# Graph attention with residual norm: VectorE moves the scores of 6 steps in 24 out of PSUM with the mask added

**Profile.** The page is one execution under the profiler, slowest core; times in us unless marked ns, Lnnn a source line. Parts: engine busy times, 40 slices in busy tenths (PEclk is TensorE's granted clock), DMA queues, the critical chain, the costliest instruction groups (busy, mean ns, idle before and its releaser), DMA issues.

```text
span 1254.8 us, 17294 instructions
## 1 busy us (share of the span) xinstructions
PE 1138.2 (91%) x6178; PEld 400.1 (32%) x6256; DVE 806.7 (64%) x1883; ACT 1075.9 (86%) x907; POOL 353.9 (28%) x482
## 2 busy tenths in 40 slices
PE   2768999989999999989999899999999899999984
PEld 1122333323333233323333233333333233333321
DVE  6846766766866666857667668667668566777500
ACT  1047899999999899998999899998999989999995
POOL 3041331331322413324313413224133233131221
PEclk9999999999999999999999999999999999999997
DMA  5780654516806267324746168052664146333000
GB/s 146 202 241 18 123 134 124 155 25 130 232 21 165 43 143 199 66 106 89 172 124 156 25 130 234 18 165 54 170 160 94 65 94 175 116 61 56 7 13 4
DMA packets 216741, 139.83 MB, mean 111 GB/s; under 512 B 197360, under 2 KB 198512, under 8 KB 216656
## 3 DMA queue, kind: packets, MB, share of 16 engines
q1 hardware_dynamic: 214112, 137.44, 43.7%
q10 hardware_dynamic: 2544, 1.29, 0.5%
HBM read 78.28 MB, written 3.07 MB: 65 GB/s over the span
## 4 chain that ended last, share of the span: by engine, by line
PE 74%; DVE 15%; ACT 6%; issue 3%; POOL 1%; SPq 1%; DMA 0%; DVEq 0%; ACTq 0%; POOLq 0%
PE turn L697 20%; PE attended L722 17%; PE scores L754 17%; PE scores L752 15%; DVE masked_out L537 8%; ACT exps L495 3%; ACT exps L474 2%; DVE masked_out L524 2%; DVE rest L573 1%; DVE masked_out L546 1%; PE turn L657 1%; PE turn L691 1%; ACT part L460 1%; PE turn L665 1%; PE turn L686 1%
## 5 line engine op out<-in xcount | busy, mean ns | idle before, releaser
L495 ACT ACTIVATE exps<-scores 128x1024 f32<-128x1024 f32 (+3 forms) x576 | 567.8, 1009 | 142.7 <-PE scores L754 137.7
L537 DVE CUSTOM_DVE_ANT_0 masked_out<-turn,mask 128x1024 bf16<-128x1024 f32 (+1 forms) x368 | 449.8, 1222 | 238.6 <-PE turn L697 230.6
L474 ACT ACTIVATE exps<-exps 128x2048 f32<-128x2048 f32 (+3 forms) x288 | 539.8, 1875 | 0.0
L754 PE MATMUL scores<-q_stack,k_stack 108*128 108x512 bf16 (+3 forms) x1152 | 432.4, 375 | 9.4 <-DMA q_stack<-shift_rows 4.1
L752 PE MATMUL scores<-mask_t,eye_b 128*128 128x512 bf16 (+3 forms) x1074 | 403.6, 376 | 7.7 <-ACT exps L495 7.7
L697 PE MATMUL turn<-k_stack,q_stack 96*128 96x512 bf16 (+1 forms) x1128 | 361.5, 385 | 44.8 <-DVE halves L537 16.2
L722 PE MATMUL attended<-exps,values 128*32 128x512 f32 (+3 forms) x2304 | 303.6, 599 | 3.0 <-ACT exps L474 3.0
L546 DVE CUSTOM_DVE_ANT_0 masked_out<-turn,mask 128x476 bf16<-128x476 f32 (+1 forms) x368 | 238.8, 649 | 46.2 <-PE turn L697 43.2
L697 PEld LDWEIGHTS turn<-k_stack,q_stack 96*128 96x128 bf16 (+1 forms) x1128 | 97.2, 100 | 338.6 <-DVE halves L537 120.0
L752 PEld LDWEIGHTS scores<-mask_t,eye_b 128*128 128x128 bf16 (+1 forms) x1152 | 115.6, 100 | 186.5 <-ACT exps L495 42.2
L754 PEld LDWEIGHTS scores<-q_stack,k_stack 108*128 108x128 bf16 (+1 forms) x1152 | 115.6, 100 | 116.6 <-issue 0.8
(11 more groups left out here) (58 smaller groups left out, 370.5 us busy)
## 6 DMA issues: line engine op xcount, KB each, us to landing
adj_in<-in_adj_dram SPq DMA_DIRECT2D x88, 750.0 KB, 5.7
q_stack<-part SPq DMA_DIRECT2D x180, 46.9 KB, 2.3
k_stack<-part SPq DMA_DIRECT2D x180, 46.9 KB, 2.2
adj_in<-in_adj_dram SPq DMA_DIRECT2D x8, 468.8 KB
x_in<-in_x_dram SPq DMA_DIRECT2D x8, 352.0 KB
residual<-in_x_dram SPq DMA_DIRECT2D x16, 128.0 KB
out_dram<-normed SPq DMA_DIRECT2D x16, 128.0 KB
mask_t<-mask SPq DMA_TRANSPOSE x96, 4.2
```

The costliest lines, as they stand in the source:

```text
L474: act.activation(both, both, ACT.Exp, scale=SCALE).then_inc(probs_ready, 1)
L495: act.activation(exps[m, g % EXPS, :, 0:width(k)], scores[m, g % 2, :, 0:width(k)], ACT.Prelu, alpha=SLOPE).then_inc(leaky_done, 1)
L537: ve.tensor_tensor_reduce(out=masked_out[n, 0, 0:2 * CHUNK], in0=wide[n, :, :].rearrange("n b m -> n (b m)"), in1=mask[n, k % 2, t, 0:2 * ...
L754: last = pe.matmul(into, k_stack[:, p, h, m0:m0 + rows], q_stack[:, p, h, n0:n0 + n], start=u in POOL_STEPS, stop=True, skip_group_check=True)
```

**Timings so far.**

| | before |
|---|---|
| median of three runs | 1255.73 us (1254.9 to 1258.28) |
| the profiled execution, its own time | 1256.75 us |
| its span | 1254.8 us |
| TensorE busy (PE) | 1138.2 us, 91% |
| ScalarE busy (ACT) | 1075.9 us, 86% |
| VectorE busy (DVE) | 806.7 us, 64% |
| GpSimd busy (POOL) | 353.9 us, 28% |
| mean granted TensorE clock | 0.991 |

**Task.**

```python
f_self  = einsum('bnf,hfd->hbnd', h, attention_kernel)
f_other = einsum('bnf,hfd->hbdn', h, attention_kernel_2)
scores = einsum('hbnd,hbdm->hbnm', f_self, f_other)      # every node with every node, d = 16
masked = a * scores
masked = where(masked >= 0, masked, 0.2 * masked)        # the leaky rule
masked = masked / sqrt(16) + where(a == 0, -1e9, 0.0)
attn = softmax(masked, axis=-1) * where(a == 0, 0.0, 1.0)
nodes = relu(einsum('bhnm,bhmo->bhno', attn, feats) + bias)
x = layernorm(x + nodes)
```

**Change tried.** In steps 1, 5, 9, 13, 17 and 21 of every chunk TensorE makes the bare scores alone. VectorE adds the turned mask while it takes them from PSUM to `exps` in SBUF, and ScalarE's leaky rule then runs in place in SBUF. TensorE may fill the PSUM buffer again once VectorE has moved it. The unused addition of the mask on GpSimd goes out.

```diff
--- before.py
+++ after.py
@@ -29,7 +29,7 @@
     LAG = 3
     ADJS = 4
 
-    POOL_STEPS = ()
+    VE_STEPS = (1, 5, 9, 13, 17, 21)
     SLOTS = 3 * TILES
 
     ctx = ExitStack()
@@ -111,7 +111,7 @@
         top_ready = sem("top_ready")
         mask_ready = sem("mask_ready")
         mask_turned = [sem(f"mask_turned{p}") for p in range(2)]
-        mask_added = sem("mask_added")
+        masked_moved = sem("masked_moved")
         part1_ready = sem("part1_ready")
         part2_ready = sem("part2_ready")
         part3_ready = sem("part3_ready")
@@ -213,9 +213,9 @@
 
             return k + 1 + (k + 1) // CPG
 
-        def pool_adds(k, u):
-
-            return len(POOL_STEPS) * k + sum(at <= u for at in POOL_STEPS)
+        def ve_adds(g):
+
+            return len(VE_STEPS) * (g // STEPS) + sum(at < g % STEPS for at in VE_STEPS)
 
         def load_stacks(eng, g, heads):
             parts = (part1, part2, part3)
@@ -302,6 +302,7 @@
                     if k > 0:
 
                         sp.wait_ge(scores_full, STEPS * k)
+                        sp.wait_ge(masked_moved, ve_adds(STEPS * k))
                     for t in range(CT):
                         turn_mask(k + 1, t)
                 for t in range(CT):
@@ -352,14 +353,6 @@
                 gp.tensor_scalar(mask[0:rows, k % 2, t, 0:N], adj_in[0:rows, n % ADJS, :], -1.0, MASKED,
                                  ALU.add, ALU.mult).then_inc(mask_ready, 1)
 
-            def add_mask(k, u):
-                g, mt, n = STEPS * k + u, u // 2, width(k)
-                m = slice(0, rows_of(mt))
-                gp.wait_ge(leaky_done, g + 1)
-                gp.tensor_tensor(exps[m, g % EXPS, :, 0:n], exps[m, g % EXPS, :, 0:n],
-                                 mask_t[m, k % 2, mt, 0:n].rearrange("m (a n) -> m a n", a=1).to_broadcast(
-                                     [rows_of(mt), 2, n]), ALU.add).then_inc(mask_added, 1)
-
             def split(g):
                 gp.wait_ge(wide_read, use_no["q_k", (g, 1)])
                 gp.tensor_scalar(part2[:, :], rest[:, :], 0.0, 1.0, ALU.add, ALU.mult).then_inc(part2_ready, 1)
@@ -425,10 +418,7 @@
                 make_mask(1, t)
 
             for k in range(CHUNKS):
-                gp.wait_ge(mask_turned[k % 2], 16 * CT * (k // 2 + 1))
                 for u in range(STEPS):
-                    if u in POOL_STEPS:
-                        add_mask(k, u)
                     if u in MASK_AT and k + 2 < CHUNKS:
                         make_mask(k + 2, MASK_AT.index(u))
                     if u == RESIDUAL_AT and k > 0:
@@ -469,8 +459,6 @@
                 at, m = (STEPS * k + 2 * mt) % EXPS, slice(0, rows_of(mt))
                 both = exps[m, at:at + 2, :, 0:width(k)].rearrange("m g h n -> m (g h) n")
                 act.wait_ge(leaky_done, STEPS * k + 2 * mt + 2)
-                if 2 * mt in POOL_STEPS or 2 * mt + 1 in POOL_STEPS:
-                    act.wait_ge(mask_added, pool_adds(k, 2 * mt + 1))
                 act.activation(both, both, ACT.Exp, scale=SCALE).then_inc(probs_ready, 1)
 
             for kind, arg in first_uses:
@@ -487,12 +475,17 @@
             for k in range(CHUNKS):
                 for u in range(STEPS):
                     g = STEPS * k + u
-                    act.wait_ge(scores_full, g + 1)
+                    m = slice(0, rows_of(u // 2))
+                    raw = scores[m, g % 2, :, 0:width(k)]
+                    if u in VE_STEPS:
+                        act.wait_ge(masked_moved, ve_adds(g) + 1)
+                        raw = exps[m, g % EXPS, :, 0:width(k)]
+                    else:
+                        act.wait_ge(scores_full, g + 1)
                     if u % 2 == 0 and g >= EXPS:
 
                         act.wait_ge(attended_done, g // 2 - EXPS // 2 + 1)
-                    m = slice(0, rows_of(u // 2))
-                    act.activation(exps[m, g % EXPS, :, 0:width(k)], scores[m, g % 2, :, 0:width(k)],
+                    act.activation(exps[m, g % EXPS, :, 0:width(k)], raw,
                                    ACT.Prelu, alpha=SLOPE).then_inc(leaky_done, 1)
                     if u % 2 == 1:
                         for slot, kind, arg in uses[k]:
@@ -600,6 +593,18 @@
                     last = ve.bn_aggr(moments[:, t, :], stats[:, t, :])
                 last.then_inc(stats_ready, 1)
 
+            def move_masked(k, u):
+                g, mt, n = STEPS * k + u, u // 2, width(k)
+                m = slice(0, rows_of(mt))
+                ve.wait_ge(scores_full, g + 1)
+                ve.wait_ge(mask_turned[k % 2], 16 * CT * (k // 2 + 1))
+                if g >= EXPS:
+
+                    ve.wait_ge(attended_done, g // 2 - EXPS // 2 + 1)
+                ve.tensor_tensor(exps[m, g % EXPS, :, 0:n], scores[m, g % 2, :, 0:n],
+                                 mask_t[m, k % 2, mt, 0:n].rearrange("m (a n) -> m a n", a=1).to_broadcast(
+                                     [rows_of(mt), 2, n]), ALU.add).then_inc(masked_moved, 1)
+
             for a in range(2):
                 rest_of(0, a)
             for a in range(2):
@@ -616,6 +621,8 @@
             REST_AFTER, STATISTICS_AT = 2, 29
             for k in range(CHUNKS):
                 for slot in range(SLOTS):
+                    if slot % 3 < 2 and slot // 3 * 2 + slot % 3 in VE_STEPS:
+                        move_masked(k, slot // 3 * 2 + slot % 3)
                     if slot == SUMS_AT and k > 0:
                         empty_attended(k - 1)
                     for s, kind, arg in uses[k]:
@@ -743,16 +750,19 @@
                 for u in range(STEPS):
                     g, mt, pair = STEPS * k + u, u // 2, u % 2
                     if g >= 2:
-                        pe.wait_ge(leaky_done, g - 1)
+                        if (g - 2) % STEPS in VE_STEPS:
+                            pe.wait_ge(masked_moved, ve_adds(g - 2) + 1)
+                        else:
+                            pe.wait_ge(leaky_done, g - 1)
                     rows, m0, n0, n = rows_of(mt), mt * TILE, c * CHUNK, width(k)
                     for j in range(2):
                         h = 2 * pair + j
                         into = scores[0:rows, g % 2, j, 0:n]
-                        if u not in POOL_STEPS:
+                        if u not in VE_STEPS:
                             pe.matmul(into, eye_b[0:rows, 0:rows], mask_t[0:rows, k % 2, mt, 0:n],
                                       start=True, stop=False, skip_group_check=True)
                         last = pe.matmul(into, k_stack[:, p, h, m0:m0 + rows], q_stack[:, p, h, n0:n0 + n],
-                                         start=u in POOL_STEPS, stop=True, skip_group_check=True)
+                                         start=u in VE_STEPS, stop=True, skip_group_check=True)
                     last.then_inc(scores_full, 1)
                     if pair == 1:
                         produce_in_slots(k, 3 * mt + 1)
```

**Forecast.** The prediction took TensorE to bound the kernel where the change acts, with ScalarE close behind. 63 us saved less 30 given back made 33 us won: 1223 us, range 1192 to 1262, faster with 0.70.

**Effect.** The edit cost 3.0% of the run time.

The changed kernel takes 1294.12 us (median of four runs, 1293.62 to 1294.67) against 1255.78 us before: a ratio of 1.0302, 95% interval 1.0284 to 1.032. It is 38.3 us slower, and lies above the forecast range of 1192 to 1262 us.

What follows compares the result with a forecast made beforehand.

Steps and rivals of the forecast that it cites:

- What bounds the kernel: Where the change acts: TensorE bounds, with three quarters of the chain; ScalarE close behind, 1075.9 us busy of 1254.8.
- TensorE's saving of 63 us: TensorE's mask products in the six steps of each chunk: 288 left out at 0.22 us each give 63 us.
- A move takes 1.22 us: VectorE's 144 moves of 128x1024 from PSUM: 1.22 us each, 176 us together, busy time from 807 to 983 us.
- 30 us given back: Moves delaying VectorE's reads for the next wide product, and leaky rules starting late: together they lose 30 us.
- The strongest way to the other side: VectorE's order on the loop: each move costs 0.5 us more than TensorE's 0.44 saved; about 1270 us; slower 0.22.
- The even step and the Exp cover most of the handoff: ScalarE's leaky rule starts 1.3 us or more after its scores; the even step's rule and preceding exp cover most.

**Why the prediction was wrong.**

**Main cause.** VectorE's added work stands in its order ahead of its reads of `turn`, and TensorE cannot fill that one buffer again before they are done. A stand-in for the move, an addition of nearly the same length (1265 ns in the mean for the move's 1196), put at the same places in the kernel before with nobody waiting for it, made that kernel 35.2 us slower (1290.99 us). With the 288 mask products left out as well, the same addition cost 60.3 us (1272.58 for 1212.27 without it): more than the 43.6 us that leaving them out had won. TensorE's waits for the reads of the wide half went up with it, from 140.9 to 201.2 us. With all waits of the change kept but its moves cut from 1196 to 202 ns the kernel took 1222.73 us, 71.4 less than the change and 33 less than before; this shortens both VectorE's queue and the delay of the leaky rule. The last 21.5 us, from 1272.58 to 1294.12, came when the moves were real and ScalarE and TensorE waited for them.

**What bounds the kernel: right for the kernel before, not for the changed one.** The prediction put TensorE first and ScalarE close behind. The chain was 74% TensorE before. With the change it was 35% TensorE and 36% VectorE. The Trainium skill's Perfetto Trace Analysis (Identifying the Most-Contended Engine) goes by occupancy for Vector, Scalar and GpSimd engines, the most-contended engine being the one with the highest. Here the measurement says otherwise for the changed kernel: VectorE was busy 74% and ScalarE 83%, while the chain was 36% VectorE and 17% ScalarE.

**TensorE's saving of 63 us: right in sign, too large.** The mask products taken out, with only the Exp's factor changed besides, gave 43.6 us (1212.27 us). The estimate of 0.22 us a product came out only in the chunks in which the next graph's q_k products are made: such a chunk went from 51.3 to 48.7 us, which is its 12 products. The other two kinds won 1.4 and 1.9 us for 2.6. What bound them then is not shown. ScalarE came to 88% busy and from 6% to 15% of the chain, SyncE's issuing of DMAs from 1% to 12%.

**A move takes 1.22 us: right.** The records say 1.22 to 1.23 us for 128x1024, and 1196 ns in the mean, because a third of the moves are 952 wide. VectorE's busy time rose by 148.0 us and not by 176. The records of the moves add up to 172.2 us, and neighbouring records overlap: a move is listed from 747.43 for 1.22 us and the read behind it from 748.57. The Trainium skill's VectorE: DVE Perf Modes (Why PSUM operands drop a tier) allows fp32 operands from PSUM no more than the 1x rate. The trace is in line with it, as the moves took no less than the wide reads of PSUM (1.22 us for 1024 elements), though no run has the same move at another rate.

**30 us given back: this step failed.** It was to cover both the load, which is VectorE's added time in its queue, and the handoff, which is the leaky rule that starts late because it waits for the move. The runs put 60.3 us on the load and leave 21.5 us for the handoff, 81.8 us together (the split is uncertain by some 9 us, as the stand-in addition was 62 ns longer than the move). So the change comes to -43.6 + 60.3 + 21.5 = +38.2 us. This agrees with the measured 38.3 by construction, since each term is a difference of two neighbouring runs. The prediction had the inputs to see it: TensorE waited 120.0 us for VectorE's reads already. The two engines traded one single buffer in turns, so VectorE's time there was on the loop in part already. It expected some of the moves to delay the next wide product. Measured as a mean over all 144, cutting each move short by 1.0 us won 71.4 us, about 0.5 us a move. TensorE's waits for the wide half's reads rose from 120.0 us before to 194.0 in the changed kernel.

**The strongest way to the other side, named and priced too low.** It was VectorE in order on the loop, each move costing 0.5 us more than the 0.44 us it saves: about 1270 us, with a chance of 0.22. The mechanism is what happened. Its own sum does not come out: 0.5 us more for each of 144 moves is 72 us, about 1328 us, and a cost of 0.5 in place of 0.44 is 9 us, about 1264. By the runs a move cost (60.3 + 21.5) / 144 = 0.57 us, and its relief brought 43.6 / 144 = 0.30 us.

**The even step and the Exp cover most of the handoff: right for two chunks in three.** It said that the even step's rule and the Exp hide most of the late start of the leaky rule. The kernel without the mask products and with the stand-in addition has the same relief and load, and nobody in it waits for a move. In the two kinds of chunk without q_k products the changed kernel took what this one took: 49.9 us for 49.9, and 46.1 for 46.4. In the third kind, with q_k products, it took 19.1 us more over seven chunks. Part of it is a slower TensorE. In one such chunk of the changed kernel the granted clock was 0.62 in the mean of a stretch of 9 us, and 0.50 in five of them, which is 1.2 GHz for 2.4. Ahead of it lies a stretch of 3 us in which TensorE was busy 1.09 us (columns: length, busy time of TensorE, its weight load, VectorE, ScalarE and GpSimd with counts, granted clock, DMA share, GB/s):

```profile
728.00:731.00 3.00, 1.09 (x6) 0.37 (x5) 1.02 (x2) 3.00 (x4) 0.68 (x1) 1.00 0.00 0
731.00:740.00 9.00, 8.59 (x37) 2.25 (x35) 6.41 (x18) 4.75 (x4) 5.12 (x4) 0.62 0.05 6
733.00:738.00 5.00, 5.00 (x19) 1.23 (x20) 3.00 (x9) 2.39 (x2) 1.98 (x1) 0.50 0.08 10
740.00:758.00 18.00, 17.48 (x95) 5.41 (x87) 16.47 (x36) 15.22 (x13) 8.03 (x8) 1.00 0.59 101
```

In a chunk of the kernel before, at the same place, TensorE was busy 1.68 of 3 us and the clock stayed:

```profile
707.00:710.00 3.00, 1.68 (x7) 0.60 (x7) 2.16 (x5) 2.90 (x3) 2.30 (x2) 1.00 0.00 0
710.00:733.00 23.00, 21.69 (x118) 7.46 (x121) 18.02 (x48) 19.50 (x17) 11.57 (x11) 1.00 0.40 71
```

Over its six full chunks of this kind the changed kernel had a mean granted clock of 0.94 in four and 0.97 in two. The kernel with the stand-in had 1.00 in four and 0.97 in two, and the kernel before 0.97 in one. With the fifth move at step 19 and no longer at step 17, chunks of this kind took 53.2 us at a granted clock of 1.00 and 54.9 to 55.2 at 0.94. So by an estimate from these the clock is worth some 1.7 to 2.0 us in such a chunk. About 2.1 us (53.2 for the 51.1 of the kernel with the stand-in) are left at the full clock. The Trainium skill's TensorE: Matmul & The Clock Gate (What's actually happening) has the clock fall to 1.2 GHz after idleness. The trace agrees as to the order: the wait comes first (1.91 us ahead of the product at 730.29), then the products start 0.43 us apart (736.68, 737.11 and 737.54 us) in place of 0.22.

Which wait in these chunks costs the 2.1 us stays open. The one for step 17's move, in front of the copy of the q_k product, was suspected; with that move at step 19 the time was 1294.52 us, no better. With the moves at steps 0, 4, 8, 12, 16 and 20 it was 1293.94 us.

**What to carry to other kernels.**

Before work is moved to an engine that looks idle, ask what waits for that engine now. If another engine alternates with it over one buffer, each added instruction ahead of the reads counts on the loop in part, however low its busy share: here from a fifth to a half of it. The stand-in additions made VectorE busy 157.5 us longer and cost 35.2 us in the kernel before, and 60.3 us for 156.1 with TensorE relieved; cutting the moves short won 71.4 us for 143.0. Of the relief, put at 63 us, 43.6 came; what took over from TensorE is not shown.

A cheap test is an operation of the same length at the same place that nobody reads. It has to be run together with the relief. Here the load alone (+35.2 us) and the relief alone (-43.6) would have added up to a gain of 8.4 us, while both in one kernel were 16.8 us slower than before. That run alone would have spoken against the change before its handoff was written.

**What the runs showed of the hardware.**

A cost of the stand-in addition was not expected. In the kernel with the additions and without the mask products, GpSimd's conversion of the mask took 1672 ns in the mean, beside additions that read both operands from SBUF:

```profile
L355 POOL TENSOR_SCALAR mask<-adj_in 128x1500 bf16<-128x1500 f32 x96 | 160.5, 1672 | 22.2 <-DMA adj_in<-in_adj_dram 13.7 <-issue 1.1
```

In the changed kernel, whose moves read one operand from PSUM, it took 1491 ns, as before:

```profile
L353 POOL TENSOR_SCALAR mask<-adj_in 128x1500 bf16<-128x1500 f32 x96 | 143.2, 1491 | 21.2 <-DMA adj_in<-in_adj_dram 13.7
```

The Trainium skill's GPSIMD Engine Reference (Specifications) tells of contention with VectorE instructions that have two SBUF inputs. The two rows agree with it: 12% longer with such instructions, unchanged with moves out of PSUM. Over all its work GpSimd was busy 424.0 us there, for 353.3 in the changed kernel. It had 1% of the chain in both, which speaks for a small side effect on the time; no run measures it.
